# A two-layer post-norm decoder on eight cores: scales moved to other operands, the causal zeroing moved into matmuls, two sums transposed before their norms, row-contiguous loads, and new orders and banks

## The edit

- The gate and up scales stay out of `w_gu`. The tanh of silu takes half the gate scale per partition, in pieces of 128 channels, and the product of half gate scale and up scale goes into `w_dn` with the down scale.
- `l0_z` is gone. 16 more matmuls in each `l0_P` add -1e30 above the diagonal before the exponential. `nh_first` and `pick0` go away.
- `c_xT` and `m_xT` transpose `yb`, the sum ahead of its norm. For the cross attention the row factor is put onto q by a broadcast (`c_f`, `c_q`), the gate's tanh and the maxima (`c_nh`); for this, `w_o1` is centred by two VectorE operations. For the experts, `w_m` is centred with a matmul of 1/256 (`m_w`) and two VectorE subtractions, and the router's tanh takes the factor. The LayerNorm application `c_ln` on VectorE goes away.
- The eps of most norms enters through extra columns of `bn_aggr` in place of a GpSimd addition.
- Arrays are laid out on the host so that each load has one row per partition; several loads are joined. The broadcast scales (832 KB) are gone, and the 0.5 of `w_oc` becomes a 2.0 in the ones columns of the values.
- `norm_w` is applied on GpSimd, the mask on ScalarE.
- All orders and banks are new. Zero matmuls stand at 24 stages (39 in all) where 9 stood at the first.

```diff
 PE_ORDER = """
-l0_qk0.0:01*9 l0_qk1.0:23 l0_qk0.1:45 l0_qk1.1:67 l0_S0.0:02 l0_vv.0:6 bias.0:7 l0_S1.0:40 l0_vv.1:6 l0_mx0.0:7 l0_S0.1:24 l0_P0.0:60 l0_S1.1:24
-l0_mx0.1:6 l0_mx1.0:7 l0_P1.0:06 l0_P0.1:24 l0_mx1.1:0 l0_V0a.0:1 l0_V0b.0 l0_V1a.0 l0_V1b.0 l0_P1.1:62 l0_V0a.1:4 l0_V0b.1 l0_o.0:5 l0_V1a.1 l0_V1b.1
-x0_S0.0:06 c_kv.1:2 l0_o.1:3 x0_S1.0:40 c_kv.0:2 x0_mx0.0:3 x0_P0.0:64 x0_S0.1:20 x0_mx1.0:6 x0_S1.1:24 x0_P1.0:60 x0_mx0.1:2 x0_V0.0:3 x0_P0.1:46
-x0_mx1.1:2 x0_V1.0 x0_P1.1:04 x0_V0.1:3 f_xT.0:2 x0_V1.1 f_gu0.0:6 f_gu1.0:0 f_xT.1:1 f_gu0.1:4 f_gu1.1:2 f_o.0:3 f_o.1:2 l1_xT.0:3 l1_qkv.0:61
-l1_xT.1:0 l1_P0.0:42 l1_qkv.1:61 l1_V0a.0:0 l1_V0b.0 l1_P0.1:42 l1_o.0:6 l1_V0a.1:7 l1_V0b.1 l1_o.1:1 c_xT.0:0 c_qg.0:4 c_xT.1:5 c_S0.0:26 c_qg.1:1
-c_mx.0:0 c_S0.1:42 c_P0.0:60 c_mx.1:4 c_V0a.0:5 c_V0b.0 c_P0.1:26 c_o.0:0 c_V0a.1:1 c_V0b.1 c_o.1:4 m_xT.0:5 m_x.0:2 m_a.0:3 m_xT.1:0 m_a.1:6 m_b.0:7
-m_x.1:3 m_o.0 m_b.1:1 m_o.1
+l0_qk0.0:01*7 l0_S0.0:24*2 l0_qk1.0:67*1 l0_qk0.1:10 l0_qk1.1:45 l0_vv.1:1 l0_S1.0:26 l0_mx0.0:1 l0_vv.0:0*1 l0_S0.1:42*1 l0_P0.0:06 l0_mx1.0:4
+l0_P1.0:42 l0_mx0.1:0 l0_V0a.0:1 l0_V0b.0 l0_S1.1:64 l0_V1a.0 l0_V1b.0 bias.0:0 l0_P0.1:42*2 l0_o.0:1 l0_mx1.1:0*1 l0_P1.1:64 x0_S0.0:02*2 l0_V0a.1:6
+l0_V0b.1 l0_V1a.1 l0_V1b.1 x0_S1.0:04 c_kv.1:7*1 x0_mx0.0:6 x0_P0.0:24 l0_o.1:6 x0_mx1.0:7*1 x0_P1.0:02 x0_S0.1:64 x0_V0.0:0*1 x0_V1.0 x0_S1.1:26*2
+x0_mx0.1:1 x0_P0.1:40 c_kv.0:2 x0_mx1.1:3 x0_P1.1:46 m_w.0:3 x0_V0.1:0 x0_V1.1 f_xT.0:1 f_gu0.0:6*1 f_xT.1:1 f_gu1.0:0 f_gu0.1:4 f_gu1.1:2 f_o.0:1
+f_o.1:0 l1_xT.0:1 l1_qkv.0:42*2 l1_xT.1:3 l1_P0.0:06*1 l1_qkv.1:24 l1_V0a.0:5 l1_P0.1:06 l1_V0b.0 l1_o.0:4*1 l1_V0a.1:5 l1_V0b.1 c_xT.0:6 l1_o.1:7*1
+c_qg.0:45 c_S0.0:60 c_f.1:2 c_xT.1:3 c_f.0:5*1 c_qg.1:23 c_S0.1:06 c_mx.0:5 c_P0.0:24 c_mx.1:6*4 c_P0.1:02 c_V0a.0:7 c_V0b.0 c_V0a.1:6*1 c_V0b.1
+c_o.0:7 c_o.1:2 m_xT.0:3 m_a.0:6 m_xT.1:7 m_x.1:3*2 m_a.1:2*1 m_b.0:7*1 m_x.0:6*1 m_o.0 m_b.1:7 m_o.1
...
 DVE_ORDER = """
-l0_kb0.0 l0_kb1.0 l0_kb0.1 l0_kb1.1 l0_S0a.0 l0_S0b.0 bias.0 l0_S1a.0 l0_S1b.0 l0_S0a.1 l0_S0b.1 l0_S1a.1 l0_S1b.1 w_f1.0 w_f2.0 l0_t.0 l0_n.0 w_f0.0
-l0_o.0 l0_ln.0 l0_t.1 l0_n.1 x0_S0a.0 x0_S0b.0 l0_o.1 x0_S1a.0 x0_S1b.0 l0_ln.1 mask.0 x0_S0a.1 x0_S0b.1 x0_S1a.1 x0_S1b.1 mask.1 w_c.0 x0_t.0 x0_n.0
-x0_r.0 x0_ln.0 x0_t.1 x0_n.1 x0_r.1 x0_ln.1 f_gu0.0 f_gu1.0 f_gu0.1 f_gu1.1 f_o.0 f_ln.0 f_o.1 f_ln.1 l1_k.0 l1_v.0 l1_P0a.0 l1_P0b.0 l1_k.1 l1_v.1
-l1_P0a.1 l1_P0b.1 l1_o.0 c_xn.0 l1_o.1 l1_ln.0 c_xn.1 l1_ln.1 c_S0a.0 c_S0b.0 c_S0a.1 c_S0b.1 c_t.0 c_n.0 c_o.0 c_t.1 c_n.1 c_ln.0 c_o.1 c_ln.1 m_a.0
-m_b.0 m_a.1 m_b.1 m_o.0 m_o.1 m_ln.0 m_ln.1
+l0_kb0.0 l0_S0b.0 l0_kb1.0 l0_S0a.0 l0_kb0.1 l0_kb1.1 l0_S1a.0 l0_S1b.0 l0_S0a.1 l0_S0b.1 l0_S1b.1 l0_t.0 bias.0 l0_n.0 l0_S1a.1 l0_o.0 l0_ln.0
+x0_S0a.0 x0_S0b.0 l0_t.1 x0_S1b.0 l0_n.1 x0_S1a.0 l0_o.1 w_d0.0 l0_ln.1 x0_S0a.1 x0_S0b.1 x0_t.0 x0_S1a.1 x0_S1b.1 x0_n.0 x0_r.0 w_d1.0 w_o.0 x0_ln.0
+m_w0.0 x0_t.1 x0_n.1 x0_r.1 x0_ln.1 w_d2.0 f_gu0.0 w_d3.0 w_oc.0 f_gu1.0 w_d4.0 w_d5.0 f_gu0.1 f_gu1.1 f_o.0 f_ln.0 f_o.1 m_w1.0 f_ln.1 l1_k.0 l1_v.0
+l1_P0a.0 l1_P0b.0 l1_k.1 l1_v.1 l1_P0a.1 l1_P0b.1 l1_o.0 l1_o.1 l1_ln.0 c_S0b.0 c_S0a.0 c_q.0 c_nh.0 c_q.1 c_S0b.1 c_S0a.1 c_nh.1 l1_ln.1 c_t.0 c_n.0
+c_t.1 c_n.1 c_o.0 c_o.1 m_a.0 m_b.0 m_a.1 m_b.1 m_o.0 m_o.1 m_ln.0 m_ln.1
...
 """
 SP_ORDER = """
-load.0 load.1 load_r.0 load_r.1 load_x.0 load_x.1 w_gu0.0 w_gu1.0 w_dn.0 w_scale.0 w_qv1.0 w_o1.0 w_decay.0 w_qkc.0 w_vgc.0 w_m.0 load_m.0 load_m.1
-out.0 out.1
+x_qk.0 x_qk.1 w_gu0.0 load_r.1 load_x.1 w_gu1.0 load_r.0 load_m.1 w_o1.0 load_m.0 load_x.0 w_kvc.0 w_dn.0 w_qv1.0 w_decay.0 w_qgc.0 w_m.0 out.0 out.1
 """
...
+            def power(w, held, factor):
+
+                nc.gpsimd.tensor_tensor(st[w.u][:, factor:factor + 1], st[w.u][:, held:held + 1], minus_half, ALU.pow).then_inc(rstd_ready[w.u], 1)
 
             def rstd(w, layer):
 
 
                 wait_use(pool, w, var_ready, VAR_USE[layer])
-
-                by, eps, held, factor = (1.0 + RMS_EPS, RMS_EPS * LN_EPS, 12, 14) if layer == "c_rms" else (1.0, LN_EPS, 10, 11)
-                nc.gpsimd.tensor_scalar(st[w.u][:, held:held + 1], st[w.u][:, 9:10], by, eps, ALU.mult, ALU.add).then_inc(eps_added[w.u], 1)
-
-                wait_use(pool, w, eps_added, NORM_USE[layer])
-                nc.gpsimd.tensor_tensor(st[w.u][:, factor:factor + 1], st[w.u][:, held:held + 1], minus_half, ALU.pow).then_inc(rstd_ready[w.u], 1)
-
-
-            pool.wait_ge(small_loaded, 16)
+                if layer in EPS_USE:
+                    by, eps, held, factor = (1.0 + RMS_EPS, RMS_EPS * LN_EPS, 13, 14) if layer == "c_rms" else (1.0, LN_EPS, 15, 12)
+                    nc.gpsimd.tensor_scalar(st[w.u][:, held:held + 1], st[w.u][:, 11:12], by, eps, ALU.mult, ALU.add).then_inc(eps_added[w.u], 1)
+
+                    wait_use(pool, w, eps_added, EPS_USE[layer])
+                    power(w, held, factor)
+                else:
+                    power(w, 11, 12)
+                if layer == "c_rms":
+
+                    wait_use(pool, w, rstd_ready, NORM_USE["c_rms"])
+                    nc.gpsimd.tensor_scalar(st[w.u][:, 16:17], st[w.u][:, 14:15], 0.5, None, ALU.mult).then_inc(half_factor_ready[w.u], 1)
+                if layer == "c":
+
+                    nc.gpsimd.tensor_scalar(st[w.u][:, 8:9], st[w.u][:, 11:12], D * LN_EPS, None, ALU.mult).then_inc(eps_ready[w.u], 1)
+                    wait_use(pool, w, rstd_ready, NORM_USE["c"])
+                    nc.gpsimd.tensor_scalar(st[w.u][:, 17:18], st[w.u][:, 12:13], 0.5, None, ALU.mult).then_inc(half_factor_ready[w.u], 1)
 
...
+                elif stage in ("w_n0", "w_n1"):
+
+                    k = int(stage[-1])
+                    wait_landed(pool, "w_qgc")
+                    nc.gpsimd.tensor_scalar(w_qgc[:, k, :], w_qgc[:, k, :], norm_w[:, k:k + 1], None, ALU.mult).then_inc(c_scaled, 1)
...
-                elif stage[:-2] == "l0_z":
-
-                    scores, k = f"l0_P{stage[-2]}", "ab".index(stage[-1])
-                    wait_freed(pool, w, scores, k)
-                    p = p_place(w, scores, k)[0]
-                    by_head = pb[:, p, :].rearrange("p (h n) -> p h n", n=128)
-                    nc.gpsimd.affine_select(by_head, by_head, [[0, 8], [1, 128]], ALU.is_ge, 0.0, base=0, channel_multiplier=-1).then_inc(p_clear[p], 1)
...
-                elif stage == "c_q":
-                    slot = wait_full(act, w, "c_qg")
-                    nc.scalar.activation(qt[u][:, :, :], at_bank(slot)[:, 0:D].rearrange("p (k n) -> p k n", k=KT), ACT.Copy).then_inc(q_ready[u], 1)
+                elif stage == "c_f":
+                    slot = wait_full(act, w, stage)
+                    nc.scalar.activation(fb[u][:, :], at_bank(slot)[:, 0:128], ACT.Copy).then_inc(bank_free[slot], 1)
                 elif stage == "c_g":
 
-                    slot = wait_full(act, w, "c_qg")
-                    nc.scalar.activation(gb[u][:, :], at_bank(slot)[:, D:2 * D], ACT.Tanh, scale=0.5).then_inc(bank_free[slot], 1)
+                    wait_use(act, w, half_factor_ready, 1)
+                    slot = wait_full(act, w, "c_qg", 1)
+                    nc.scalar.activation(gb[u][:, :], at_bank(slot)[:, 0:D], ACT.Tanh, scale=st[u][:, 16:17]).then_inc(bank_free[slot], 1)
...
+                    if enters(ACT_STEPS, w, stage, "f_gu0", "f_gu1"):
+                        act.wait_ge(half_gate_set, 1)
                     s = wait_full(act, w, stage)
-                    nc.scalar.activation(gate_space(u)[:, first:first + n], at_bank(s)[:, 0:n], ACT.Tanh, scale=0.5).then_inc(tanh_ready[u], 1)
+                    for a in range(n // 128):
+                        j, rows = first // 128 + a, 128 if first + 128 * a < 640 else 64
+                        nc.scalar.activation(gate_space(u)[0:rows, 128 * j:128 * j + 128], at_bank(s)[0:rows, 128 * a:128 * a + 128], ACT.Tanh,
+                                             scale=half_gate[0:rows, j:j + 1]).then_inc(tanh_ready[u], 1)
...
-            def scale_gate_up(k):
-
-                wait_landed(dve, "w_gu0", "w_gu1", "w_scale")
-                for first, n, by, at_scale in ((0, 512, bc_gs, 0), (512, 512, bc_us, 0), (1024, 192, bc_gs, 512), (1216, 64, bc_us, 640), (1280, 128, bc_us, 512)):
-                    cols = w_gu[:, k, first:first + n]
-                    nc.vector.tensor_tensor(cols, cols, by[:, at_scale:at_scale + n], ALU.mult).then_inc(f_scaled, 1)
-
...
-            def scale_down():
-
-                wait_landed(dve, "w_dn", "w_scale")
-                for j in range(FT):
-                    nc.vector.scalar_tensor_tensor(w_dn[:, j, :], w_dn[:, j, :], 0.5, bc_ds, ALU.mult, ALU.mult).then_inc(f_scaled, 1)
...
+            def centre_out():
+
+                wait_landed(dve, "w_o1")
+                nc.vector.tensor_reduce(row_sum[:, :], w_o1[:, :, :], AX.X, ALU.add).then_inc(o_summed, 1)
+
+            def centred_out():
+
+                dve.wait_ge(o_summed, 1)
```

(108 more changed lines are left out.)

368 lines of the change are left out of this document (171 added, 197 removed).

## The program it belongs to

```python
# layer 0
h = softmax(causal(q @ k.T / sqrt(8)) + alibi) @ v          # 32 heads of 8, q, k, v from x @ W_attn + b_attn
x = ln(x + h @ W_proj + b_proj)
x = ln(x + xattn(x, ctx))                                   # 8 heads of 16 rows, softmax over ctx channels, no weights
g, u = (x @ gate_w.T) * gate_s, (x @ up_w.T) * up_s         # 704 hidden channels
x = ln(x + ((silu(g) * u) @ down_w.T) * down_s)
# layer 1
h = decayed linear attention(x)                             # 16 heads of 16, mask lam**(i-j), no softmax
x = ln(x + h @ w_out.T + b_out)
xn = rmsnorm(x) * norm_w                                    # eps 1e-6
h = softmax(masked(xn @ wq.T, ctx @ wk.T) / 4) @ (ctx @ wv.T)   # 16 heads of 16
x = ln(x + (h @ wo.T) * sigmoid(xn @ wg.T))
top2, w = two largest of x @ router_w.T, softmax of the two
x = ln(x + x @ weight.T + 2 * sum_e w[e] * (x @ lora_A[e].T) @ lora_B[e].T)
```

## The kernel as it stood

| what | value |
|---|---|
| median of 3 runs | 138.12 us (138.1 to 138.96) |
| profiled execution, its own time | 137.89 us |
| span of the profiled core 1, slowest of 8 (132.3 to 136.2) | 136.2 us |
| PE busy | 98.0 us, 72% |
| DVE busy | 83.9 us, 62% |
| ACT busy | 41.6 us, 31% |
| POOL busy | 30.2 us, 22% |
| mean granted TensorE clock, core 1 | 0.926 |
| share of the chain that ended last | PE 41%, DVE 23%, DMA 16%, issue 9%, SP queue 4% |
| read from HBM | 10.88 MB |
| zeroing of exponentials on POOL, 8 of 128x1024 | 9.5 us, 1217 ns each |

### Profiler output for the unedited kernel

One profiled execution on the slowest core, in us unless ns is written; L12 is line 12 of the kernel. 1 busy time (PEld: TensorE's weight loads), 2 busy tenths in 40 slices (PEclk: granted clock), 3 DMA queues, 4 the chain that ended last, 5 costly groups with the idle time before them and its releaser, 6 DMA issues.

```text
span 136.2 us, 3277 instructions; the slowest of 8 cores (132.3 to 136.2 us)
## 1 busy us (share of the span) xinstructions
PE 98.0 (72%) x1373; PEld 75.2 (55%) x1373; DVE 83.9 (62%) x175; ACT 41.6 (31%) x83; POOL 30.2 (22%) x60
## 2 busy tenths in 40 slices
PE   6849586684552598599679899899977867638730
PEld 2539254463440576378559798688646545427410
DVE  0052949759996908992826716558576764564871
ACT  0073513593600033917540311121112444500200
POOL 8105036669322002000021000430025000022021
PEclk9995999999999559959999999999999999995995
DMA  2999967999969400000000000000000000000002
GB/s 55 246 271 306 336 260 244 190 292 133 269 217 272 125 0 2 0 7 5 0 5 0 0 0 0 0 7 0 0 5 0 0 5 0 5 0 0 0 2 77
DMA packets 6671, 11.36 MB, mean 83 GB/s; under 512 B 896, under 2 KB 4608, under 8 KB 6528
## 3 DMA queue, kind: packets, MB, share of 16 engines
q1 hardware_dynamic: 5280, 9.64, 25.5%
q10 hardware_dynamic: 1376, 1.51, 4.0%
HBM read 10.88 MB, written 0.26 MB: 82 GB/s over the span
## 4 chain that ended last, share of the span: by engine, by line
PE 41%; DVE 23%; DMA 16%; issue 9%; SPq 4%; ACT 2%; POOL 2%; POOLq 0%; DVEq 0%
PE psum L845 11%; DMA w_gu<-in_w_gu 11%; PE psum L1124 8%; PE psum L838 7%; DMA scales<-in_scales 6%; DVE w_gu L609 4%; PE psum L909 3%; PE psum L999 2%; DVE kz L680 2%; DVE nh L649 2%; PE psum L924 2%; DVE kz L696 2%; DVE st L653 2%; PE psum L1149 1%; SPq L392 1%
## 5 line engine op out<-in xcount | busy, mean ns | idle before, releaser
L649 DVE TENSOR_REDUCE nh<-psum 128x8 bf16<-128x1024 f32 (+1 forms) x20 | 23.3, 1215 | 3.3 <-PE psum L944 1.7
L431 POOL TENSOR_SCALAR st<-st 128x1 f32<-128x1 f32 x14 | 2.8, 200 | 81.0 <-DVE st L654 80.8
L467 POOL TENSOR_SCALAR_AFFINE_SELECT pb<-pb 128x1024 f32<-128x1024 f32 x8 | 9.5, 1217 | 6.2 <-ACT pb L502 6.2
L1124 PE MATMUL psum<-xt,w_gu 128*128 128x128 f32 x88 | 10.4, 277 | 0.5 <-ACT xt L490 0.5
L502 ACT ACTIVATE pb<-psum,small 128x1024 f32<-128x1024 f32 x8 | 8.4, 1114 | 7.2 <-PE psum L888 7.2
L1124 PEld LDWEIGHTS psum<-xt,w_gu 128*128 128x128 f32 x88 | 10.0, 192 | 1.0 <-ACT xt L490 0.8
L502 ACT ACTIVATE pb<-psum 128x1024 f32<-128x1024 f32 x8 | 7.9, 1024 | 5.6 <-PE psum L913 5.5
L981 PE MATMUL psum<-pb,v 128*32 128x128 f32 x192 | 6.9, 276 | 3.0 <-issue 2.2
L662 DVE TENSOR_SCALAR xs<-yb,st 128x256 f32<-128x256 f32 x12 | 4.8, 403 | 5.9 <-POOL st L434 5.9
L680 DVE STREAM_TRANSPOSE kz<-psum 128x512 f32<-128x512 f32 x6 | 4.3, 709 | 6.4 <-PE psum L999 4.5
L838 PE MATMUL psum<-xa,w_qk 128*128 128x128 f32 x32 | 6.4, 382 | 2.3 <-DMA xa<-in_xa 1.9
(11 more groups left out here) (136 smaller groups left out, 196.7 us busy)
## 6 DMA issues: line engine op xcount, KB each, us to landing
w_gu<-in_w_gu SPq DMA_DIRECT2D x2, 704.0 KB, 14.0
xo<-in_xo SPq DMA_DIRECT2D x2, 512.0 KB, 12.5
decay<-in_decay SPq DMA_DIRECT2D x1, 1024.0 KB, 8.2
scales<-in_scales SPq DMA_DIRECT2D x1, 832.0 KB, 7.8
w_dn<-in_w_dn SPq DMA_DIRECT2D x1, 768.0 KB, 5.6
w_qk<-in_w_qk ACTq DMA_DIRECT2D x2, 256.0 KB, 5.1
xa<-in_xa SPq DMA_DIRECT2D x2, 256.0 KB, 9.9
w_qk<-in_w_qk SPq DMA_DIRECT2D x1, 512.0 KB, 5.5
```

The costliest lines, as they stand in the source:

```text
L467: nc.gpsimd.affine_select(by_head, by_head, [[0, 8], [1, 128]], ALU.is_ge, 0.0, base=0, channel_multiplier=-1).then_inc(p_clear[p], 1)
L649: nc.vector.tensor_reduce(dst, at_bank(s).rearrange(dims, **kw), AX.X, ALU.max, negate=True).then_inc(bank_free[s], 1)
L1124: ins = nc.tensor.matmul(at_bank(s)[:, 128 * a:128 * a + 128], w_gu[:, k, first + 128 * a:first + 128 * a + 128], xt[u][:, k, :], start=(k ...
```

## Forecast, written ahead of the run

VectorE's weight scaling was taken to bound 29 to 41 us, TensorE nearly alone from 53 us. Gains 5.3 + 2.4 + 0.6 + 1.2 + 2.0 less 0.9 and 1.0 gave 9.6 us; predicted 127.5 us, range 121.5 to 133.

## On the chip

Faster: a run takes 10.7% less time than it did.

The changed kernel takes 123.38 us (median of 10 runs, 122.82 to 125.05), the kernel before 138.57 us in the same comparison (137.69 to 140.45). The ratio is 0.8928, with a 95% interval from 0.8875 to 0.898. The gain is 15.2 us. The profiled execution took 123.26 us; its slowest core, again core 1, has a span of 121.3 us. In some executions of these kernels the cores of one die show a lower granted clock and the time is longer (here once, 134.94 us with cores 4 to 7 between 0.858 and 0.870, left out of the median), so a median of four runs can be off by some microseconds.

A forecast was written before the change was run, and what follows sets the result against it.

The forecast's parts named there:

- VectorE's scaling holds 5.3 us of the chain, and all of it is gained: Between 29 and 41 us, VectorE's gate and up scaling holds 3.96 and 1.32 us of waits; removing both gains 5.3 us.
- 2 us of clock come back as waits go and zero matmuls fill gaps: From 45 to 52 us, TensorE's 6.14 us at clock 0.55 would be 3.4 at full; 2 of 2.8 us regained.
- A norm falls off the path twice, 2.4 us: Ahead of cross attention and experts, two GpSimd steps and the normalisation, 1.2 us, leave the chain each time; 2.4 us gained.
- TensorE nearly alone from 53 us on: From 53 us on, TensorE carries the chain nearly alone, so only what shortens a handover counts.
- The zeroing held the value products back, 1.2 us: GpSimd's zeroing delayed the value products by up to one operation; removing it gains 1.2 us.
- 0.6 us from the eps: The eps addition of 0.20 us leaves three other norms on the chain; 0.6 us gained.
- 1.0 us for centring and the tanh in pieces: Added cost of centring two weight sets and the FFN's tanh in pieces, estimated at 1 us.
- the 1.7 us of the forecast: Added cost of 64 more mask matmuls, 1.7 us, half of it on the path.
- Better orders, perhaps a microsecond: The better orders may add another microsecond of gain, beyond the summed 9.6 us.
- The rival, 30 zero matmuls all in the way for 142 us,: Slower side: 30 added zero matmuls, 0.44 us each, all delay ready work; 13.3 us against 9.6 gained gives 142 us.

## Review

### Why the prediction was right in direction and range, and too small by 4.1 us

It said 127.5 us, in a range from 121.5 to 133, faster with a chance of 0.91. The changed kernel took 123.38 us. Main cause of the 15.2 us, as far as the runs show: two waits in the first layer that covered for each other, VectorE's scaling of the gate and up weights and the late landing of the cross attention's weights, worth 5.5 us when both go in the old kernel (138.83 to 133.37 us), 7.0 us on the median core (the median of the eight cores' spans in the profiles; the time is that of the slowest core). Next come the transposes of the sums ahead of their norms, worth 4.7 us in the new kernel (128.11 us with the wait for the norms put back, 123.38 without), 2.5 us on the median core. The rest has no run of its own: about 5 us of the time (15.2 - 5.5 - 4.7) and 7 of the 16.5 us of the median core. From the other side, with VectorE's work on these weights put back as mere work (4.1 us of it), the changed kernel took 125.2 us, 1.8 us more, and its median core 4.0 us more (121.9 against 117.9). The sum of the forecast came near by luck in part: of its 9.6 us, 7.3 stood for the scaling and the clock behind it, and that pair gives 7.0 us on the median core only with the loads moved too, which the forecast left out.

- **"VectorE's scaling holds 5.3 us of the chain, and all of it is gained": this step failed.** With the scales taken off alone, the kernel before took 139.28 us against 138.83. TensorE's list had the context product next, and that waited for a 256 KB transfer that landed at 45.8 us; its idle time grew from 2.20 to 5.36 us on core 1, and all eight cores waited there. The chain of waits gives what ended last, not what would end last once a piece is out. With only the loads reordered the gain was about 1 us, as VectorE had become the last. The row that held the warning is the product's start at 45.86 us, at the landing of a load that it did not even read. The 5.3 us were also not the price of the scaling alone: its first five operations took 5.12 us with GpSimd's zeroing beside them, the same five on the other half of the weights 1.85 us without.
- **"2 us of clock come back as waits go and zero matmuls fill gaps": the mechanism was half right.** The three groups of the context product and the next projection took 5.87 us at a granted clock near 0.55 and 3.32 us at full clock, 2.55 us less, once both waits were gone, with no zero matmul added. So the lost wait brought the clock back. Leaving the 32 zero matmuls behind the start out of the changed kernel gave 123.67 us against 123.38: no gain of theirs is measured, though the granted clock then fell to 0.66 and 0.83 between 35 and 45 us on three of eight cores that had 1.00 with them. The Trainium skill, "TensorE: Matmul & The Clock Gate", Part 1 (the HAM clock gate), says that the slow state is the default and that activity releases it; the trace agrees in that TensorE came out at half clock on core 1 behind idle times of 2.20 us in the old kernel, 5.36 us with the scales off alone and 5.58 us with the loads reordered alone.
- **"A norm falls off the path twice, 2.4 us": right for the new kernel, and mis-sized.** Making the transposes wait for their norms again costs 4.7 us in time and 2.5 us on the median core. The waits that came back were 1.23 and 1.00 us on core 1, near the 1.2 us each of the forecast. In the old kernel only the first of the two stood on core 1's path; ahead of the experts the transposes started at 122.06 us right behind TensorE's own product, so the second is a cost that the new order would have had, and that its size came out is luck. What goes beyond the waits is the clock on single cores: from the experts' first transpose to the end, three of eight cores took 13.2 to 13.6 us in place of 11.9, and the slowest, core 4, had a granted clock of 0.66 behind the wait where core 1 had 1.00. Its span was 125.1 us, against 121.3 for the slowest core without the waits. The path between, "TensorE nearly alone from 53 us on", was also read too simply: of these 83 us of the old chain TensorE holds 48 and VectorE 20.
- **"The zeroing held the value products back, 1.2 us": not borne out.** With it back on GpSimd the changed kernel took 122.84 us, and in the old order, with both first-layer waits gone, the mask in its place even cost 5.3 us (133.37 to 138.65 us). Where the zeroing did cost time is VectorE: it stretched the scaling beside it, as the last section shows. The forecast had no term for that.
- **"0.6 us from the eps" and "1.0 us for centring and the tanh in pieces"** were not tried by themselves. For the tanh there is a trace: from the first FFN transpose to its last product the old kernel took 12.3 us on the median core and 12.5 us with the tanh in pieces, so that part costs 0.2 us. The 64 mask matmuls cost 2.0 us of TensorE's time (1.7 to 3.7 us), near the 1.7 us of the forecast.
- **"Better orders, perhaps a microsecond": the rest, and undersized if it is the orders.** Its cause stays open. One candidate is the scaling of the down weights, which even with both first-layer waits gone kept VectorE for 4.95 us ahead of the first attention's sums (core 1, with the zeroing beside it); the change moves it behind the next attention, and the cross scores start at 35.1 us on the median core in place of 38.6. The faster loads are another: 6671 packets became 3039, the bytes read fell from 10.88 to 10.17 MB, and in the two windows between 12 and 36 us the rate rose from 282 and 205 to 311 and 255 GB/s. The weights of the cross attention, put back behind the decay table in the changed kernel, still landed at 35.4 us, ahead of their first use at 41.9, and the kernel took 123.34 us. The Trainium skill, "DMA: Bandwidth & Descriptors", section "Why small descriptors are slow (HBM only)", gives each packet a fixed overhead; the trace agrees in direction, but fewer bytes and fewer packets were not separated. Orders and banks were not tried one by one either, as they hang together with the stages.
- **The rival, 30 zero matmuls all in the way for 142 us,** did not come: all 39 took 14.9 us, but only 6.9 us of it (5.7% of the span) lay on the chain, and without the 32 behind the start the time is the same within the scatter of four runs, so they stood mostly where TensorE would have waited anyhow.

### What to carry to other kernels

A piece of the chain of waits is worth only the distance to the next wait of the engine behind it. Before crediting it, move the rows that follow forward by hand and check each against the landing of every load in the groups that they wait for, also those that they don't read. Two such waits are tested by a run each and a run with both. Two more habits follow. A wait of a microsecond on TensorE can cost more than its length on the cores where the clock falls behind it, so look at every core and not only at the one profiled. And before a VectorE operation is priced by its row, look at what GpSimd does at the same time. Padding with zero matmuls deserves a run without it.

### What the runs showed of the hardware

VectorE's scaling of weights slows down where GpSimd zeroes exponentials at the same time. On core 1 of the kernel before, with its two halves of `w_gu` in the same five shapes:

```profile
29.00 5.12 DVE L609 TENSOR_TENSOR w_gu<-w_gu,scales 128x512 f32<-128x512 f32 x5 [1.61 <-DMA scales<-in_scales]
...
38.98 1.85 DVE L609 TENSOR_TENSOR w_gu<-w_gu,scales 128x512 f32<-128x512 f32 x5
```

```profile
28.60 5.24 POOL L467 TENSOR_SCALAR_AFFINE_SELECT pb<-pb 128x1024 f32<-128x1024 f32 x4 [1.94 <-ACT pb L502]
```

On core 6 the first five came ahead of the zeroing and took 1.90 us. The six operations on `w_dn` behave alike: 2.09 us on core 1, between two stretches of zeroing, 3.87 us on the same core with the loads reordered, where 2.60 us of zeroing fall beside them, and 4.95 us with both first-layer waits gone, against 2.45 us when the mask had then taken the zeroing's place. So taking the zeroing off GpSimd also relieves VectorE in the old order; no run takes off the zeroing alone there.

TensorE also breaks off in the middle of a row of like matmuls that wait for nothing. The changed kernel's chain has it here:

```profile
25.69 0.99 PE psum L977 x26
26.68 3.11 issue
29.79 0.65 PE psum L977 x6
```

The break comes behind the same instruction on one core and the next, not at the same time: after 38 of 64 value products both in the kernel before (2.25 us) and with scales and loads changed (1.54 us); after 26 of 32 in the changed kernel and with its load moved (3.11 and 2.47 us); after 5 of 16 with the mask added (2.40 us). In the kernel before six of eight cores have it at this place, with 1.03 to 2.52 us, in the changed one four, with 1.19 to 3.11 us. With the zero matmuls left out it moves to other instructions, such as the fourth of 16 of a later group (five cores, 0.99 to 2.09 us). The instruction queue moved 11 packets of 16 KB in the kernel before and 12 in the changed one, spread over the span, and in the changed kernel one of them falls between 26 and 28 us. That TensorE waits there for its own instructions, behind the loads, fits all of this, but no run isolates it. It is also what the mask ran into in the old order: more instructions in the loading time are not free, even where the engine has room for their work.
